# Expert outputs of the first batch: stored in block order and gathered by token, instead of scattered, in a sorted mixture-of-experts stage

## What was changed

The result scatters of the first batch are gone. SP stores the outputs of block n as they are, in block order (`store_y(n)`, issued between `load_x` and `load_down` of block n + 3). In the second batch POOL gathers them by token: `get_y` issues 32 indirect transfers of 128 rows with the positions `pos[0]` of the sort as addresses, three in each of its steps 18 to 25, behind `put_y`, for tiles 0 to 2, and eight after the last `put_y`, for tile 3. `back` of the first batch's tiles and `dest` of its blocks are gone. The sums of tiles 0, 1 and 2 are in blocks 22, 25 and 27 (`SUM_AT`); ScalarE's norm comes two blocks behind each instead of one, SP's store four blocks behind (tiles 1 and 2 after the last block). Tile 3 is finished last of all, behind the four tiles of the second batch (`ORDER`, `TURN`), with buffers of its own for the gathered rows (`yl`). `kept(n)` gives the semaphore that tells that `ysb[n % 6]` is free. The second batch's own outputs are scattered and loaded as before.

```
+        ORDER = (0, 1, 2, 4, 5, 6, 7, 3)
+        TURN = {u: r for r, u in enumerate(ORDER)}
+        SUM_AT = {NBK + 7: 0, NBK + 10: 1, NBK + 12: 2}
...
         yl = [v.rearrange("p k (c q) -> p k c q", c=CH) for v in
-              (xs[0][:, :, :], xs[1][:, :, :], h0[:, 0:2, :], h0[:, 2:4, :])]
+              (xs[0][:, :, :], xs[1][:, :, :], h0[:, 0:2, :], xT_sb[:, 0:2, :], h0[:, 2:4, :], xs[0][:, :, :],
+               xs[1][:, :, :], h0[:, 0:2, :])]
...
+        def kept(n):
+
+            if n < NBK:
+                return s_yst[n % RY], 16 * (n // RY + 1)
+            return s_ysc[n % RY], 16 * CH * len(range(n, NBK - 1, -RY))
...
+            def store_y(n):
+
+                sp_.wait_ge(s_ysb, n + 1)
+                sp_.dma_start(ys_d[0].rearrange("(n p c) q -> n p c q", p=P, c=CH)[n, :, :, :], ysb[n % RY]).then_inc(s_yst[n % RY], 16)
+
...
             def store(u):
-                sp_.wait_ge(s_norm["ln4"], u + 1)
-                sp_.dma_start(out[:, CH * u:CH * (u + 1), :], o_sb[u % 4]).then_inc(s_out[u % 4], 16)
+                r = TURN[u]
+                sp_.wait_ge(s_norm["ln4"], r + 1)
+                sp_.dma_start(out[:, CH * u:CH * (u + 1), :], o_sb[r % 4]).then_inc(s_out[r % 4], 16)
...
                         load_x(n + 2)
+                    if 3 <= n < NBK + 3:
+                        store_y(n - 3)
                     load_down(n, e)
-                    for u in range(NT // NB):
-                        if n == NBK + 6 + 2 * u:
-                            back(u)
-                        if n == NBK + 9 + 2 * u:
-                            store(u)
+                    if n - 4 in SUM_AT and n < last - 1:
+                        store(SUM_AT[n - 4])
+            store(1)
+            store(2)
             for u in range(NT // NB, NT):
                 back(u)
-            for u in range(NT // NB - 1, NT - 1):
+            for u in ORDER[3:]:
                 store(u)
-            store(NT - 1)
...
-                    u, at = divmod(n - NBK - 8, 2)
-                    if 0 <= u < NT // NB - 1 and at == 0 and f == 2:
-                        ln_act(act, "ln4", u, o_sb[u % 4])
+                    if n - 2 in SUM_AT and f == 2:
+                        r = TURN[SUM_AT[n - 2]]
+                        ln_act(act, "ln4", r, o_sb[r % 4])
...
                 for n in (NBK * b, NBK * b + 1):
                     low_x(n)
-                    weave(dest(n))
+                    if b == 1:
+                        weave(dest(n))
...
-                    u, at = divmod(n - NBK - 7, 2)
-                    if 0 <= u < NT // NB and at == 0:
+                    if n in SUM_AT:
                         if f == 0:
-                            done = finish(u)
+                            done = finish(SUM_AT[n])
                         advance(done, (0, 6, 6, 5)[f])
...
-            for u in range(NT // NB, NT):
+            for u in ORDER[3:]:
                 weave(finish(u))
...
+            def get_y(lo, hi):
+
+                if lo == 0:
+                    for n in range(NBK - RY, NBK):
+                        pool.wait_ge(*kept(n))
+                    pool.wait_ge(s_pev, TC)
+                for i in range(lo, hi):
+                    u, at = divmod(i, 2 * CH)
+                    k, c = divmod(at, CH)
+                    at = CH * u + c
+                    L.indirect_dma_start(yl[u][:, k, c, :], None, ys_d[0],
+                                         bass.IndirectOffsetOnAxis(ap=pos[0][:, k, at:at + 1], axis=0)
+                                         ).then_inc(s_yget[u], 16)
 
             def experts():
                 for n in range(NB * NBK):
                     for g in range(TC // 2):
                         if (QA + 4 + g) // FT == n:
                             norm3(TC // 2 + g)
-                    if n >= 1:
+                    if n >= NBK + 1:
                         put_y(n - 1)
+                    if 3 <= n - NBK < 11:
+                        get_y(3 * (n - NBK - 3), 3 * (n - NBK - 2))
                     if 5 <= n < 13:
                         scatter(1, 4 * (n - 5), 4 * (n - 4))
-                    u, at = divmod(n - NBK - 7, 2)
-                    if 0 <= u < NT // NB and at == 0:
-                        ln_pool(pool, "ln4", u)
+                    if n in SUM_AT:
+                        ln_pool(pool, "ln4", TURN[SUM_AT[n]])
                 put_y(NB * NBK - 1)
-                for u in range(NT // NB, NT):
-                    ln_pool(pool, "ln4", u)
+                get_y(24, 32)
+                for u in ORDER[3:]:
+                    ln_pool(pool, "ln4", TURN[u])
```

More of the change, by code:

```diff
@@ L381, in build_kernel @@
         s_yT, s_yt, s_ysb = sem("s_yT"), sem("s_yt"), sem("s_ysb")
+        s_yst, s_yget = [sem(f"s_yst{b}") for b in range(RY)], [sem(f"s_yget{b}") for b in range(4)]
         s_ysc = [sem(f"s_ysc{b}") for b in range(RY)]
@@ L472, in load_down @@
                               wd[bass.ds(e, 1), :, 2 * TILE:].rearrange("o p q -> (o p) q")).then_inc(s_wdown[n % 2], 16)
+            def store_y(n):
+                sp_.wait_ge(s_ysb, n + 1)
+                sp_.dma_start(ys_d[0].rearrange("(n p c) q -> n p c q", p=P, c=CH)[n, :, :, :], ysb[n % RY]).then_inc(s_yst[n % RY], 16)
             def back(u):
                 b, i = divmod(u, NT // NB)
[L477 to L483, removed]
+                for n in range(NB * NBK - RY, NB * NBK):
+                    sp_.wait_ge(*kept(n))
+                if u >= 5:
+                    sp_.wait_ge(s_ln["ln4"][0].sem, s_ln["ln4"][0].per * TURN[u - 5] + 2 * CH)
+                sp_.dma_start(yl[u], ys_d[b][0:2 * T, :].rearrange("(s p c) q -> p s c q", s=2, p=P)
+                              [:, :, CH * i:CH * (i + 1), :]).then_inc(s_yl[u - 4], 16)
             def store(u):
-                sp_.wait_ge(s_norm["ln4"], u + 1)
-                sp_.dma_start(out[:, CH * u:CH * (u + 1), :], o_sb[u % 4]).then_inc(s_out[u % 4], 16)
+                r = TURN[u]
+                sp_.wait_ge(s_norm["ln4"], r + 1)
+                sp_.dma_start(out[:, CH * u:CH * (u + 1), :], o_sb[r % 4]).then_inc(s_out[r % 4], 16)
             for b in range(NB):
@@ L1294, in _ @@
                 experts(b)
-            for u in range(NT // NB - 1, NT):
-                ln_act(act, "ln4", u, o_sb[u % 4])
+            for u in ORDER[3:]:
+                ln_act(act, "ln4", TURN[u], o_sb[TURN[u] % 4])
         @block.vector
@@ L1553, in finish @@
                 b, i = divmod(u, NT // NB)
[L1554 to L1558 removed]
+                r = TURN[u]
+                st, y, o = s_ln["ln4"][0], yl[u], o_sb[r % 4]
+                st.begin(r)
+                dve.wait_ge((s_yget if b == 0 else s_yl)[u % 4], 16 * 2 * CH if b == 0 else 16)
+                if r >= 4:
+                    dve.wait_ge(s_out[r % 4], 16)
                 for k in range(2):
@@ L1568, in finish @@
                         yield
-                yield from ln_stats(dve, "ln4", u, o)
+                yield from ln_stats(dve, "ln4", r, o)
             def experts(b):
@@ L1785, in put_y @@
                 pool.wait_ge(s_ysb, n + 1)
-                pool.wait_ge(s_did, n + 1)
+                pool.wait_ge(s_did, n + 1 - NBK)
                 for c in range(CH):
@@ L1896 @@
     args["xs_d"] = [nc.dram_tensor(f"x_sorted{b}", (NBK * BLK, ROW), F32).ap() for b in range(NB)]
-    args["ys_d"] = [nc.dram_tensor(f"y_back{b}", (2 * T + NBK * BLK, P), F32).ap() for b in range(NB)]
+    args["ys_d"] = [nc.dram_tensor(f"y_back{b}", ((2 * T if b else 0) + NBK * BLK, P), F32).ap() for b in range(NB)]
     build_kernel(nc, **args)
```

24 lines of the change are left out of this document (11 added, 13 removed).

## The program it belongs to

```
x = layernorm(x + mamba2(x))              # in-projection, conv, chunked SSD scan, gate, out-projection
x = layernorm(x + moe_a(x))               # 8 experts of width 64, top 2
x = layernorm(x + (x Wq^T x^T) x)         # attention without softmax, per batch
x = layernorm(x + moe_b(x))               # 8 experts of width 512, top 2
# moe_b: gates = top-2 of softmax(x router^T), divided by their sum
# out[t] = sum over the two e of token t:  gate * (relu(x[t] w1[e]^T + b1[e]) w2[e]^T + b2[e])
```

## Baseline

| | us |
|---|---|
| median of 3 runs | 698.48 (697.55 to 698.96) |
| profiled execution, its time | 695.06 |
| profiled execution, span from first to last instruction | 693.3 |
| PE busy in the span | 524.9 (76%) |
| DVE / POOL / ACT busy | 432.9 / 375.8 / 369.5 |
| mean granted TensorE clock | 0.841 of full |

### Profiler output for the unedited kernel

The page is one execution under the profiler, slowest core; times in us unless marked ns, Lnnn a source line. Parts: engine busy times, 40 slices in busy tenths (PEclk is TensorE's granted clock), DMA queues, the critical chain, the costliest instruction groups (busy, mean ns, idle before and its releaser), DMA issues.

```text
span 693.3 us, 9090 instructions
## 1 busy us (share of the span) xinstructions
PE 524.9 (76%) x2614; PEld 407.8 (59%) x2614; DVE 432.9 (62%) x1196; ACT 369.5 (53%) x735; POOL 375.8 (54%) x454
## 2 busy tenths in 40 slices
PE   4659799999999987867768888999308998767400
PEld 3536668676867675756457656887106885645300
DVE  4757988888888886673413788666104666654342
ACT  4254464757575755421305845988206895766402
POOL 1174652746455546528740753777774566446632
PEclk9578788999999998985557989999757999998855
DMA  7220423233231404001125435886127786653141
GB/s 230 69 92 21 156 60 121 55 125 81 80 108 69 145 32 135 5 5 42 49 90 168 152 121 158 249 255 194 49 92 252 228 273 203 220 175 133 38 163 45
DMA packets 30479, 85.61 MB, mean 123 GB/s; under 512 B 6880, under 2 KB 7280, under 8 KB 29056
## 3 DMA queue, kind: packets, MB, share of 16 engines
q1 hardware_dynamic: 24544, 72.92, 33.3%
q0 software_dynamic: 5888, 12.14, 5.0%
HBM read 61.37 MB, written 30.60 MB: 133 GB/s over the span
## 4 chain that ended last, share of the span: by engine, by line
PE 38%; POOL 23%; issue 14%; DVE 12%; ACT 7%; DMA 3%; SPq 0%; DVEq 0%; POOLq 0%; ACTq 0%
POOL y_back L1788 12%; PE ps L890 6%; POOL x_sorted L1779 4%; PE ps L394 3%; PE ps L827 3%; ACT x L554 2%; PE ps L395 2%; PE ps L396 2%; PE ps L795 2%; PE ps L768 2%; DVE acc L1335 2%; POOL rstdln L546 2%; PE ps L1063 1%; PE ps L909 1%; PE ps L891 1%
## 5 line engine op out<-in xcount | busy, mean ns | idle before, releaser
L1788 POOL DMA_INDIRECT y_back<-z,did x80 | 83.4, 1042 | 67.5 <-DVE z L1539 46.6
L1779 POOL DMA_INDIRECT x_sorted<-x,pos x64 | 62.4, 975 | 27.5 <-issue 18.8
L1581 DVE TENSOR_TENSOR x_lo<-acc,x_hi 128x512 fp32r<-128x512 f32 x60 | 41.1, 685 | 44.3 <-ACT x_hi L1243 44.3
L1335 DVE SCALAR_TENSOR_TENSOR acc<-raw,convw_sb,acc 128x512 f32<-128x512 f32 x72 | 60.9, 849 | 6.5 <-ACT raw L1107 5.2
L554 ACT ACTIVATE x<-x,shiftln,rstdln 128x128 f32<-128x128 f32 x80 | 32.9, 487 | 43.5 <-POOL shiftln L548 43.5
L394 PE MATMUL ps<-wst,stage 128*128 128x512 f32 x120 | 53.0, 442 | 1.1 <-ACT h_hi L1243 1.1
L1788 POOL DMA_INDIRECT y_back<-E,did x40 | 41.8, 1046 | 22.0 <-issue 11.1
L395 PE MATMUL ps<-wst,stage 128*128 128x512 f32 x120 | 50.4, 420 | 0.0
L396 PE MATMUL ps<-wst,stage 128*128 128x512 f32 x120 | 50.4, 420 | 0.0
L890 PE MATMUL ps<-Wu_sb,h 128*128 128x128 f32 x256 | 43.9, 324 | 5.2 <-DVE h L1446 5.2
L1529 DVE TENSOR_TENSOR wst<-ps,wst 128x512 fp32r<-128x512 f32 x30 | 20.6, 685 | 37.7 <-ACT wst L1214 37.7
(11 more groups left out here) (270 smaller groups left out, 1569.7 us busy)
## 6 DMA issues: line engine op xcount, KB each, us to landing
stage<-w_split SPq DMA_DIRECT2D x60, 512.0 KB, 4.6
w_split<-wst SPq DMA_DIRECT2D x8, 1024.0 KB, 9.8
xg<-x_sorted SPq DMA_DIRECT2D x30, 260.0 KB, 3.5
x_sorted<-in_pad SPq DMA_DIRECT2D x6, 1040.0 KB, 8.7
wraw<-in_w1T SPq DMA_DIRECT2D x8, 256.0 KB, 8.3
wraw<-in_w2T SPq DMA_DIRECT2D x8, 256.0 KB, 9.6
x_sb<-in_x SPq DMA_DIRECT2D x8, 256.0 KB, 3.3
xs<-y_back SPq DMA_DIRECT2D x4, 512.0 KB, 5.6
```

What stands on the lines that cost most here:

```text
L1335: s_tap.inc(V.scalar_tensor_tensor(out=a, in0=raw[:, i, k:k + TILE], scalar=convw_sb[:, i, k:k + 1], in1=a, op0=ALU.mult, op1=ALU.add))
L1581: V.tensor_tensor(h1_lo[i], h1[i], h1_hi[i].bitcast(F32), ALU.subtract).then_inc(s_hlo, 1)
L1779: L.indirect_dma_start(xs_d[b][:, :], bass.IndirectOffsetOnAxis(ap=pos[b][:, k, c:c + 1], axis=0), x3[b][:, c, :], None).then_inc(s_scat, 16)
L1788: L.indirect_dma_start(ys_d[b][:, :], bass.IndirectOffsetOnAxis(ap=did[n % RD][:, c:c + 1], axis=0), ysb[n % RY][:, c, :], None).then_inc( ...
```

## Measured

Change in run time: -3.7%.

| | before | after |
|---|---|---|
| median of 4 runs each, in turn on one chip | 698.72 (697.55 to 699.14) | 671.52 (669.69 to 672.59) |
| ratio, with its 95% interval | | 0.9625 (0.96 to 0.9649) |
| profiled execution, its time / span | 695.06 / 693.3 | 672.43 / 670.7 |
| mean granted TensorE clock | 0.841 | 0.859 |

The medians differ by 27.2 us, where 25.3 were forecast. The two spans differ by 22.6 only, since the profiled execution of before lay 3.7 under its median and that of after 0.9 above.

A forecast was written before the change was run, and what follows sets the result against it. It took POOL's scatters as the chain's largest piece by line, with TensorE waiting 27.7 us between batches. Terms −27.7 − 4.0 + 0.2 + 4.2 + 2.0 = −25.3 took 698.48 to 673.2 us; 8-in-10 range 663 to 688.

The forecast's parts named there:

- The gap: TensorE's wait between the batches goes, as POOL's token scatters no longer queue among result scatters: −27.7 us.
- gap stays: Rival at the change of batch: token scatters still end too late for data by 491.7; 701 us, chance 0.03.
- Start of the first batch: VectorE's wait for POOL's norm factors behind the first four result scatters goes: −4 us, bounds 0 and 4.9.
- Clock at the start of the second batch: Without the long rest, TensorE regains 1 us of at most 2.4; copy 15 at r = 19.3 (us after first transpose).
- SP's store at nothing: The new store ahead of the block's second weight load costs nothing: its copy runs during matmuls that load awaits anyway.
- POOL in the second batch: Blocks 18 to 27: gathers make POOL fall behind, eating the gains from fewer sums, later norms and clock: +0.2 us.
- What a gather costs: POOL's time per gather in the second batch, taken as the scatter's 1.26 us with issue.
- rival of a dear gather: Each gather costs POOL the slowest scatter's 1.91 us: +20.7, 694 us (half of it, 683); chance 0.12.
- the slower one: Gathers from 2.05 us each make the kernel slower than before; at twice the scatter's row +40.5, 714 us; chance 0.05.
- The tail: After the last result scatter: five tiles at 4.17 instead of four, +4.2, and eight gathers before the first norm, +2.0.
- DMA: Rival in the gather blocks: busier DMA engines land second weights late, 1.5 us per block over eight: +12, 685 us; chance 0.10.
- little is paid back: Rival in the second batch: POOL isn't stretched, its waits are short; −34.2 in sum, 664 us; chance 0.20.

The follow-up runs named there:

- e1_scatter8: The kernel before, with the second batch's 32 token scatters eight to a step instead of four, nothing removed: 678.36 us, ratio 0.9737.
- e3_down_first: The changed kernel, with SP loading the second weights at block 15 ahead of block 17's tokens and block 12's store: 668.29 us, ratio 0.9594.
- e4_early16: The changed kernel, the first batch's last stores sooner, 16 gathers in POOL's rest before the first result scatter, tile 2's eight one per step: 649.42 us, ratio 0.9338.
- e2_gather4: The changed kernel with one more gather in each of steps 18 to 25, eight in all, into an unread buffer: 678.49 us, ratio 0.9746.

## Looking back

### Why the prediction was right, and where it missed

**The gap** (−27.7, measured −27.9). Right, and for the stated reason: e1_scatter8 moves the same stand with nothing removed. The scatters ran without a break and the last ended at 463.5, where 467 was forecast. No part of the "gap stays" rival was seen.

**Start of the first batch** (−4.0 within 0 to 4.9, measured −4.25). VectorE's wait for POOL's factors is gone, and TensorE's clock was 1.00 in that window. The size is in part luck. From copy 0 (389.34 before, 390.16 after) to copy 14 the batch is 5.07 shorter, beyond the upper bound. Of this 2.8 come up to copy 1 and 2.3 in the blocks behind, for which the sum had no term and no run shows the cause. The first stage, which the change doesn't touch, was 0.8 longer in this execution.

**Clock at the start of the second batch, and SP's store at nothing.** This is the step that failed. The prediction had copy 15 at r = 19.3; it came at 510.12 − 487.26 = 22.9. It costed the store ahead of the second weight load at nothing, because TensorE would still be at the matmuls that this load waits for anyway. Ahead of the second weights stand the tokens of block 17 (489.63), which wait until block 15 has been transposed, and the store (490.00); the weights are issued 3.4 after the batch's start. TensorE wants them after nine matmuls. The kernel before had this order too, without the store, and the same 3.4 (522.80 − 519.41). TensorE's timeline of the kernel before, from the first of the nine matmuls to the first with second weights:

```profile
523.12 0.77 PE L394 MATMUL ps<-wst,stage 128*128 128x512 f32 x1
...
526.67 0.63 PE L396 MATMUL ps<-wst,stage 128*128 128x512 f32 x1
527.36 0.57 PE L1013 MATMUL ps<-x_hi,stage 128*128 128x512 f32 x1
```

There the nine matmuls ran at the lower clock and took 4.2 us, so the weights were used at r = 7.95 with hardly a stand. After the change they take 2.3 us, TensorE is ready at r = 4.8, and the weights let it go on at 9.4: they take 6.0 us from issue, next to the store's 256 KB, where before 4.6 were enough. So the microsecond of clock that the prediction took as gained went into the stand, 1.4 more came on top, and the stand itself brought the lower clock (window from 496: 0.78), which makes the way from there to copy 15 13.5 us for 12.3. Together that is 22.9 for 20.3, where 19.3 was forecast. e3_down_first shows that the late load is the cause of the stand. How much of it is the store's, e4_early16 lets one estimate: there SP issues the stores ahead of the tokens of block 17, and the stand is 2.54. So some 2 us of the 4.55 go with the store's place and 2.5 are left to the order that was there before. The split is rough, as e4 also runs gathers beside that load. From copy 15 to copy 20 the forecast was 32.4 and the measurement 32.33.

**POOL in the second batch** (+0.2, measured +5.2). Of the 5.0 between them, 3.5 are the late copy 15 and 1.5 belong to the blocks. The mechanism was right, term by term: the sums waited 5.5, 3.5 and 5.7 us where 5.9, 2.2 and 6.4 were forecast, the first norm 4.56 for 3.8. The second norm waited 3.20, where the prediction hid it in the sum's wait. Copy 21 came 14.56 after copy 20 (14.6 forecast), copy 22 another 6.06 (6.5), copy 23 12.63 (11.4), copy 24 12.46 (11.0), copy 26 14.82 after copy 25 (15.5). The last scatter started 7.68 after copy 29 (7.7 forecast). e2_gather4 (+8.5 for eight instructions) and e4_early16 (−20) confirm from both sides that the gathers in these blocks take back what the norms' distance and the missing sum gain.

**What a gather costs** (1.26, the scatter's). The medians are 0.95 to 0.97 and 0.30 of issue, and the landing is 2.5/4.0/6.5. The rival of a dear gather falls with that, and with it the slower one. The Trainium skill (SBUF — State Buffer, "A bandwidth-pool intuition that's wrong") has 3.1 us for a transfer that is blocked beside a copy of VectorE. The longest gather here kept POOL busy for 1.47, beside VectorE's copy 21, so the trace agrees that such transfers stretch, and stays at half of that size.

**The tail** (+6.2, measured +4.4). The eight gathers before the first norm cost almost nothing more: the norm's factors start 644.26 − 633.02 = 11.2 after the last scatter, where they started 10.0 after it before. That is 1.2; the 0.7 for stretching was not needed. The norms are 4.17 apart, as forecast, but from the first norm's factors to the end it is 26.4 for 23.2, so the fifth tile adds 3.2 and not 4.2.

**The sum.** Against the spans the forecast was −25.3 and the measurement −22.6: +3.5 from the missed weights, +1.5 from the blocks, −1.8 in the tail, −0.5 at the start and the gap. By medians the change gave −27.2, because the profiled execution of before was 2.5 us faster than the fastest of its four timed ones. So the closeness of 673.2 to 671.5 is in part luck: the terms were 2.7 us off, and the offset between the two profiled executions made that good. Of the other rivals, DMA was no bound where the gathers run (its share is 0.77 from copy 15 to 20, where the blocks keep TensorE's pace, and 0.49 from copy 20 on), and "little is paid back" fails with VectorE's waits ahead of all three sums.

**What the prediction didn't ask** is whether POOL had to be loaded there. Its own account has the scatters of tokens done by 467 and the first result scatter at r = 19.3 or later, some 40 us of rest. Its end can be used only if the blocks are in DRAM by then. The changed kernel issues its last plain store at 502.55; e4_early16 does so at 486.54, gathers from 489.44 on, and starts its first result scatter at 510.41, with 16 gathers between. That was worth 20 us.

### What to carry to other kernels

An in-order queue is read by what stands ahead of what, not only by how full it is: two numbers of order (18.4 us) and one block more of distance between a result and its user (16.4 us) gave more together than the whole change (34.6 for 26.2), which has that block of distance as well. And a saving in a queue that sets the pace is soon spent: 60 scatters went, and 24 gathers in the wrong steps took back more than the later norms and the missing sum had gained (122.9 us for 120.3 from copy 15 to the last result scatter). When a long wait goes, look at the loads right behind it: they may have been in time only because the engine came out of the wait at the lower clock. And before adding work to the queue that sets the pace, look for the stretch where the same queue rests.

### What the runs showed of the hardware beyond that

**The clock after a short stand.** TensorE's timeline of the changed kernel, around two stands of the second batch:

```profile
547.60 0.40 PE L1032 MATMUL ps<-Win_hi,stage 128*128 128x512 f32 x1
553.97 0.80 PE L1034 MATMUL ps<-Win_lo,stage 128*128 128x512 f32 x1 [5.97 <-DVE Win_lo L1601]
...
555.84 0.63 PE L407 MATMUL ps<-wst,stage 128*128 128x512 f32 x1
556.27 0.63 PE L408 MATMUL ps<-wst,stage 128*128 128x512 f32 x1
...
585.17 0.50 PE L1034 MATMUL ps<-Win_lo,stage 128*128 128x512 f32 x1 [2.13 <-DVE Win_lo L1601]
...
586.17 0.40 PE L407 MATMUL ps<-wst,stage 128*128 128x512 f32 x1
```

After the stand of 5.97 us matmuls start 0.43 apart, at the lower level (1.2 GHz); after the stand of 2.13 they stay at the upper. The stand of 2.54 in e4 was followed by the lower level too (the next two matmuls start at 493.48 and 493.91). The windows around or right behind the three longer stands (545 to 557, 576 to 588, 595 to 609) have a granted clock of 0.72, 0.80 and 0.85. A stand in these kernels therefore costs more than itself: the 251 rows of copies 20 to 29 took 60.5 us with the stands and 55.3 without. The prediction had named this as something that could make it wrong, but put no price on it. Its terms for copies 23 and 24 are short by 1.2 and 1.5, of which longer waits than forecast are 0.8 and 1.3 (4.56 for 3.8, 3.5 for 2.2).

**A scatter and a gather of the same 128 rows cost POOL the same** (0.96 and 0.95 to 0.97, with 0.30 between two), and land in about the same time (2.2/3.3/5.2 for the 60 scatters and 2.5/4.0/6.5 for the 32 gathers, min/median/max).
